# Two convolution layers with group statistics: the chunks of x for the moments come two in one transfer

## The chip, the cores and the metric

The kernel runs on one core of one Trainium2 chip. The metric is the device time of one execution in microseconds (us), lower is better. A difference of 0.5% is about what a measurement of this kernel can tell from no change.

## The reference, cut to what matters

```python
x = random.normal((8, 8, 1024, 1024), float32)       # images, channels, rows, columns

def gn(v, G=4, eps=1e-5):                            # per image, per group of 2 channels
    g = v.reshape(B, G, C // G, H, W)
    m = mean(g, axis=(2, 3, 4)); s = var(g, axis=(2, 3, 4))
    return ((g - m) / sqrt(s + eps)).reshape(v.shape)

def conv(v, weight, bias):                           # 3x3, stride 1, padding 1, 8 channels to 8
    return conv_general_dilated(v, weight, ...) + bias[None, :, None, None]

x = x + conv(gn(x), L0_weight, L0_bias)              # layer 0, its result is y
x = x + conv(gn(x), L1_weight, L1_bias)              # layer 1
```

Each layer needs the mean and variance of a whole image before the first convolution of that image can begin.

## The kernel before, in words

An image is worked off in T = 64 tasks per layer. One task is 128 partitions x 1024 float32 of output (512 KB) and takes 48 matmuls of 64 x 512. A task of layer 0 with step t needs the input groups t and t + 1 of x; a task of layer 1 goes through y from the last step to the first. The mean and the variance are folded into the weights and the bias, and each input group is split into two float16 halves before the matmuls: ScalarE writes the high half (L356, `split_high`), VectorE the low half (L667, `split_low`). ScalarE also moves each result out of PSUM (L392, `evacuate`).

**Order of the tasks.** `schedule` writes one list by hand. First the 64 tasks of layer 0 of image 0; then 6 of image 1; then, for each image b from 1 to 7, 58 pairs, pair p being task `(1, b-1, 63-p)` at the even place 2p and task `(0, b, p+6)` at the odd place 2p + 1. Each engine walks through this list in its own program, and the programs meet only through semaphores. At place n, ScalarE evacuates task n and then makes the high half for task n + 3 (`LOOK = 3`). VectorE, at place n, takes the moments of y if the task is of layer 0 (L679), then gathers the chunks of that place (L528), then makes the low half for task n + 3 (L667), in this order.

**The moments of x.** They come from a second copy of x, `x_rows`, read in 64 chunks of 128 partitions x 1024 float32 (512 KB) per image. `gather` takes two `bn_stats` over a chunk and counts `chunk_done` up by one. The chunks of image 0 come ahead of all else, through eight buffers (`FIRST_RING`), which are the slots 0 to 7 of `y_cache`. Those of the later images come through four buffers (`RING`), the last four slots of `y_cache`. In the first 64 tasks two chunks of image 1 belong to each of the places 0 to 7 and one to each of the places 8 to 55. In the pairs of image b the chunks of image b + 1 belong to the even places of p = 3 to 53: two where p is divisible by 4, one elsewhere. The last image has no chunks beside it.

**SyncE's queue.** SyncE issues every load in the order of the task list: for place n first the group of x (`load_x`, L299, two buffers) or of y (`load_y`, L310, two buffers; the 26 last groups of y stay in `y_cache` and need no load), then the chunks of that place (`load_chunk`, L293). It waits in this order too. The wait of a group of x is for the low half of the group that had its buffer, two groups earlier. The wait of chunk i is for the gather of chunk i - 4:

```python
elif index >= RING:
    sp.wait_ge(chunk_done, CHUNKS * image + index - RING + 1)
```

GpSimd issues the stores of y (L746, steps below 38) and of the result (L743), and writes the padding into each group of x as soon as it has landed (L719), which ScalarE waits for.

Of the kernel before, what the change touches and what calls it, by code (L numbers as in the profile page):

```python
# [13 lines left out]
P = 128  # L14
# [3 lines left out]
LANES = 2  # L18
# [6 lines left out]
RING = 4  # L25
FIRST_RING = 8
CHUNKS = 64
CACHED = 26
# [93 lines left out]
def conv_preact_program(nc, x, x_rows, band, delta, bias, ones, mask, own_mask, pad_mask, out, out_edge):  # L122
    B, IN_GROUPS = x.shape[0], x.shape[1]
    T = IN_GROUPS - 1
    SEAM = T - CACHED
    W = LANES * PAIRS
# [8 lines left out]
    def new_groups(k):  # L135

        if k.layer == 0:
            return (0, 1) if k.step == 0 else (k.step + 1,)
        return (T, T - 1) if k.step == T - 1 else (k.step,)

    def place(layer, image, g):

        return IN_GROUPS * image + (g if layer == 0 else T - g)
# [7 lines left out]
    def cached(layer, g):  # L151
        return layer == 1 and g > SEAM


    def load_place(image, g):
        return (SEAM + 1) * image + SEAM - g

    def load_owner(at):
        image, n = divmod(at, SEAM + 1)
        return image, SEAM - n  # L160
# [5 lines left out]
    with ExitStack() as ctx:  # L166
        def sb(name, shape, dt):
            return ctx.enter_context(nc.sbuf_tensor(name, shape, dt))

        def sem(name):  # L170
            return ctx.enter_context(nc.semaphore(name))
# [5 lines left out]
        y_cache = sb("y_cache", [P, CACHED, LANES, PAIRS], F32)  # L177
# [5 lines left out]
        x_moments = sb("x_moments", [P, CHUNKS * 12], F32)  # L183
# [42 lines left out]
        scale_step = sem("scale_step")  # L226
        x_loaded = [sem(f"x_loaded{s}") for s in range(2)]
        y_loaded = [sem(f"y_loaded{s}") for s in range(2)]
        first_loaded = [sem(f"first_loaded{s}") for s in range(FIRST_RING)]
        chunk_loaded = [sem(f"chunk_loaded{s}") for s in range(RING)]  # L230
        chunk_done = sem("chunk_done")
        padded = sem("padded")
        high_done = [sem(f"high_done{l}") for l in range(2)]
# [21 lines left out]

        def chunk_place(image, index):

            if image == 0:
                s = index % FIRST_RING
                return y_cache[:, s, :, :], first_loaded[s], index // FIRST_RING  # L260
            n = CHUNKS * (image - 1) + index
            s = n % RING
            return y_cache[:, CACHED - RING + s, :, :], chunk_loaded[s], n // RING

        def source(layer, image, g):
            if layer == 0:
# [10 lines left out]

        @block.sync
        def _(sp):
            def load_chunk(image, index):  # L280
                buffer, signal, use = chunk_place(image, index)
                if image == 0:
                    if index >= FIRST_RING:
                        sp.wait_ge(chunk_done, index - FIRST_RING + 1)
                elif index >= RING:
                    sp.wait_ge(chunk_done, CHUNKS * image + index - RING + 1)
                elif image >= 2:

                    step = T - RING + (CHUNKS * (image - 1) + index) % RING
                    sp.wait_ge(low_done[1], place(1, image - 2, step + 1) + 1)  # L290
                    if step == T - 1:
                        sp.wait_ge(y_end_stored, 16 * (image - 1))
                sp.dma_start(buffer, x_rows[image, index, :, :].rearrange("p (l n) -> p l n", l=LANES)).then_inc(signal, 16)  # L293

            def load_x(image, g):
                at = place(0, image, g)
                if at >= 2:
                    sp.wait_ge(low_done[0], at - 1)
                sp.dma_start(x_in[:, at % 2, :, :], x[image, g, :, :, :]).then_inc(x_loaded[at % 2], 16)  # L299

            def load_y(image, g):
                at = load_place(image, g)
                if at >= 2:
                    before = load_owner(at - 2)
                    sp.wait_ge(low_done[1], place(1, *before) + 1)
                signal = y_loaded[at % 2]
                if g > 0:
                    n = SEAM * image + g - 1
                    sp.wait_ge(y_stored[n % 2], 16 * (n // 2 + 1))
                    sp.dma_start(y_in[:, at % 2, :, :], y[image, g - 1, :, :].rearrange("p (l n) -> p l n", l=LANES)  # L310
                                 ).then_inc(signal, 16)
                    return

                sp.wait_ge(y_end_stored, 16 * (image + 1))
                sp.dma_start(y_in[:, at % 2, 1, :], y_end[image, :, 0, :]).then_inc(signal, 16)
                sp.dma_start(y_in[HALF:P, at % 2, 0, :], y_end[image, 0:HALF, 1, :]).then_inc(signal, 16)
                sp.dma_start(y_in[0:HALF, at % 2, 0, :], y_end[image, HALF:P, 1, :]).then_inc(signal, 16)

            for index in range(CHUNKS):
                load_chunk(0, index)  # L320
            for n, k in enumerate(tasks):
                for g in new_groups(k):
                    if k.layer == 0:
                        load_x(k.image, g)
                    elif not cached(1, g):
                        load_y(k.image, g)
                for image, index in chunks_at.get(n, ()):
                    load_chunk(image, index)

        @block.scalar  # L330
        def _(act):
# [165 lines left out]
        def _(dve):  # L497
# [23 lines left out]

            def gather(image, index):

                buffer, signal, use = chunk_place(image, index)
                dve.wait_ge(signal, 16 * (use + 1))
                for lane in range(LANES):
                    at = index * 12 + 6 * lane
                    last = nc.vector.bn_stats(x_moments[:, at:at + 6], buffer[:, lane, :])  # L528
                last.then_inc(chunk_done, 1)

            links = [0, 0]
# [150 lines left out]
            for index in range(CHUNKS // 2):  # L682
                gather(0, index)
            find_top()
            for index in range(CHUNKS // 2, CHUNKS):
                gather(0, index)
# [4 lines left out]
            for n, k in enumerate(tasks):  # L691
                if k.layer == 0:
                    moments_of_y(n, k)
                for image, index in chunks_at.get(n, ()):
                    gather(image, index)
                for item in early.get(n, ()):
                    chain_part(*item)
                for m in splits.get(n, ()):
                    split_low(tasks[m])
                for item in late.get(n, ()):  # L700
                    chain_part(*item)
# [121 lines left out]
def lay_input(x):  # L823

    import numpy as np

    B, _, H, W = x.shape
    steps = H // (4 * BANDS)
    xp = np.zeros((B, C, H + 4, W + 2), np.float32)
    xp[:, :, 1:H + 1, 1:W + 1] = x  # L830
    xp = xp.reshape(B, C, H // 4 + 1, 4, W // 2 + 1, 2)
    laid = np.empty((B, steps + 1, 2, 2, 4, C, LANES, W // 2 + 1), np.float32)
    for q in range(BANDS):
        laid[:, :, q % 2, :, :, :, q // 2, :] = xp[:, :, steps * q:steps * (q + 1) + 1].transpose(0, 2, 5, 3, 1, 4)
    return laid.reshape(B, steps + 1, P, LANES, W // 2 + 1)
# [40 lines left out]
```

## Time and profile before

| | |
|---|---|
| median of 3 runs | 3458.54 us (3448.04 to 3460.95) |
| profiled execution | 3448.99 us, span 3447.2 us |
| mean granted TensorE clock | 0.95 of full speed |
| busy share of the span | TensorE 84%, VectorE 78%, ScalarE 67%, GpSimd 24% |

Busy time is that of instructions on data; the issue of a transfer isn't counted. The span runs from the first instruction to the last; the profiled execution is 1.8 us longer than its span and lies 9.5 us under the median of the runs.

### The profile page before, as it was taken

To read this page: it belongs to the slowest core of one execution; us is meant where nothing else is said; L and a number is where in the kernel's file an instruction comes from. 1 tells how busy PE (TensorE), PEld (TensorE's weight loads), DVE (VectorE), ACT (ScalarE), POOL (GpSimd) and SP (SyncE) were. 2 spreads that over 40 slices of the span, in tenths; PEclk is the share of its full clock that TensorE was granted. 3 is DMA by queue.
4 is the path that set the end of the run, shared out by engine and by line. 5 is a ranking of instruction groups with operands and counts; after the bars stand their busy time and mean duration, and the time that the engine had idled before them with its cause. 6 is when DMAs were issued, how large, how long until landed. Compare 5 with 4: busy or idle time off the path is not lost.

```text
span 3447.2 us, 111813 instructions
## 1 busy us (share of the span) xinstructions
PE 2884.0 (84%) x50080; PEld 1539.2 (45%) x50080; DVE 2693.5 (78%) x3789; ACT 2311.5 (67%) x2097; POOL 824.7 (24%) x1893
## 2 busy tenths in 40 slices
PE   0356679898998989889898988989898989999886
PEld 0123345454544454444444454445454545555443
DVE  9467979798888878888897878889797987777432
ACT  0134557676777767777676767778576767887665
POOL 0011013222322222222232223222232223322221
PEclk9779989999999999999999999999899999999898
DMA  9479759998899969999899979999799988998386
GB/s 395 148 276 338 250 180 395 406 401 300 330 398 408 386 235 391 403 397 336 291 394 410 391 258 354 402 404 375 245 392 411 402 287 277 335 343 292 148 273 237
DMA packets 315218, 1145.68 MB, mean 332 GB/s; under 512 B 35696, under 2 KB 35952, under 8 KB 314736
## 3 DMA queue, kind: packets, MB, share of 16 engines
q1 hardware_dynamic: 194816, 705.26, 56.7%
q0 software_dynamic: 118912, 432.59, 31.2%
q8 instruction: 391, 6.41, 0.7%
q10 hardware_dynamic: 1008, 0.68, 0.1%
q14 instruction: 91, 0.75, 0.1%
HBM read 705.85 MB, written 432.54 MB: 330 GB/s over the span
## 4 chain that ended last, share of the span: by engine, by line
DMA 39%; DVE 29%; PE 18%; ACT 7%; issue 2%; POOL 1%; SPq 0%; ACTq 0%; DVEq 0%; POOLq 0%
DMA x_in<-x 35%; PE conv L459 18%; DVE split L667 14%; ACT split L356 6%; DVE x_moments L528 6%; DVE y_moments L679 5%; DMA y_in<-y 3%; POOL x_in L719 1%; DMA out<-o_out 1%; DVE mv_x L544 1%; ACT y_out L392 1%; DVE mv_y L548 1%; DMA y<-y_out 1%; ACT y_cache L392 0%; ACT o_out L392 0%
## 5 line engine op out<-in xcount | busy, mean ns | idle before, releaser
L459 PE MATMUL conv<-split,w_high 64*64 64x512 f16 x32768 | 2291.0, 389 | 339.8 <-ACT y_out L392 228.0
L459 PEld LDWEIGHTS conv<-split,w_high 64*64 64x64 f16 x32768 | 998.1, 109 | 1235.4 <-ACT y_out L392 296.6
L459 PE MATMUL conv<-split,w_low 64*64 64x512 f16 x16384 | 1299.8, 387 | 0.0
L667 DVE SCALAR_TENSOR_TENSOR split<-x_in,factor,split 128x1026 f16<-128x1026 f32 x520 | 665.3, 1281 | 460.1 <-ACT split L356 453.7
L356 ACT ACTIVATE split<-x_in,factor 128x1026 f16<-128x1026 f32 x520 | 596.0, 1148 | 604.2 <-POOL x_in L719 596.3
L392 ACT ACTIVATE o_out<-conv,shift,undo 128x1024 f32<-128x1024 f32 x504 | 603.9, 1198 | 194.9 <-PE conv L459 162.2
L459 PEld LDWEIGHTS conv<-split,w_low 64*64 64x64 f16 x16384 | 518.3, 109 | 422.9 <-issue 44.1
L528 DVE BATCH_NORM_STATS2 x_moments<-y_cache 128x6 f32<-128x512 f32 x1024 | 644.1, 679 | 8.4 <-DMA y_cache<-x_rows 7.6
L719 POOL TENSOR_TENSOR x_in<-x_in,pads 128x4 f32<-128x4 f32 x520 | 206.2, 397 | 1517.9 <-DMA x_in<-x 1465.2
L667 DVE SCALAR_TENSOR_TENSOR split<-y_in,factor,split 128x1024 f16<-128x1024 f32 x312 | 396.7, 1272 | 141.4 <-ACT split L356 141.1
L392 ACT ACTIVATE y_out<-conv,shift,undo 128x1024 f32<-128x1024 f32 x304 | 363.0, 1194 | 89.6 <-PE conv L459 61.5
L679 DVE BATCH_NORM_STATS2 y_moments<-y_out 128x6 f32<-128x512 f32 x608 | 389.2, 682 | 41.0 <-ACT y_out L392 40.5
L743 POOL DMA_DIRECT2D out<-o_out x512 | 290.2, 567 | 487.1 <-ACT o_out L392 472.4
L356 ACT ACTIVATE split<-y_in,factor 128x1024 f16<-128x1024 f32 x312 | 355.7, 1140 | 64.3 <-DMA y_in<-y 49.9
L667 DVE SCALAR_TENSOR_TENSOR split<-y_cache,factor,split 128x1024 f16<-128x1024 f32 x208 | 263.3, 1270 | 34.8 <-ACT split L356 34.8
L679 DVE BATCH_NORM_STATS2 y_moments<-y_cache 128x6 f32<-128x512 f32 x416 | 266.0, 681 | 18.1 <-ACT y_cache L392 17.7
L392 ACT ACTIVATE y_cache<-conv,shift,undo 128x1024 f32<-128x1024 f32 x208 | 248.5, 1195 | 43.0 <-PE conv L459 42.9
L746 POOL DMA_DIRECT2D y<-y_out x304 | 164.8, 542 | 452.5 <-ACT y_out L392 439.1
L356 ACT ACTIVATE split<-y_cache,factor 128x1024 f16<-128x1024 f32 x208 | 235.7, 1138 | 13.8 <-DVE w_low L646 13.8
L733 POOL COPY rim<-split 128x4 f16<-128x4 f16 x520 | 137.0, 264 | 87.1 <-DVE split L667 86.9
L420 PE MATMUL stat<-mv_x,ones_sb 128*128 128x4 f32 x16 | 4.5, 350 | 130.7 <-DVE mv_x L544 130.7
L356 ACT ACT_TABLE_LOAD x1 | 1.3, 1283 | 104.7 <-POOL x_in L724 104.7
(67 smaller groups left out, 362.6 us busy)
## 6 DMA issues: line engine op xcount, KB each, us to landing
x_in<-x SPq DMA_DIRECT2D x520, 513.0 KB, 6.8
y_cache<-x_rows SPq DMA_DIRECT2D x512, 512.0 KB, 8.1
out<-o_out POOLq DMA_DIRECT2D x512, 512.0 KB, 6.8
y<-y_out POOLq DMA_DIRECT2D x304, 512.0 KB, 7.1
y_in<-y SPq DMA_DIRECT2D x304, 512.0 KB, 6.7
y_end<-y_cache POOLq DMA_DIRECT2D x8, 512.0 KB, 5.9
y_in<-y_end SPq DMA_DIRECT2D x8, 256.0 KB, 2.9
y_in<-y_end SPq DMA_DIRECT2D x16, 128.0 KB, 4.2
```

Of the source, the lines that this page charges most:

```text
L356: nc.scalar.activation(half_of(l, b, g, 0), source(l, b, g), ACT.Identity, scale=factor[l][:, of:of + 1]).then_inc(high_done[l], 1)
L392: nc.scalar.activation(to, conv[:, n % 2, :, :], ACT.Identity, scale=undo[l][:, of:of + 1], bias=shift[l][:, of:of + 1]).then_inc(evac_don ...
L459: last = pe.matmul(conv[lane * HALF:(lane + 1) * HALF, n % 2, h, :], weights[l][ks, of, dg, dn, :], split[l][ks, slot, half, lane, dn:dn + ...
L528: last = nc.vector.bn_stats(x_moments[:, at:at + 6], buffer[:, lane, :])
L544: last = nc.vector.bn_aggr(mv_x[:, g, :], x_moments[:, g * size:(g + 1) * size])
L548: link(1, nc.vector.bn_aggr(mv_y[:, :], y_moments[:, :]))
L667: nc.vector.scalar_tensor_tensor(half_of(l, b, g, 1), source(l, b, g), factor[l][:, of:of + 1], half_of(l, b, g, 0), ALU.mult, ALU.subtrac ...
L679: last = nc.vector.bn_stats(y_moments[:, at:at + 6], src)
L719: ins = nc.gpsimd.tensor_tensor(ends, ends, pads[:, b % 2, 4 * variant:4 * variant + 4].rearrange("p (l e) -> p l e", l=LANES), ALU.add)
L733: nc.gpsimd.tensor_copy(rim[:, :, :, g, 0], split[1][:, at % RING, :, :, PAIRS]).then_inc(rim_taken, 1)
L743: pool.dma_start(out[b, t, :, :, :], o_out[:, m % 2, :, :]).then_inc(o_stored[m % 2], 16)
L746: pool.dma_start(y[b, t, :, :].rearrange("p (l n) -> p l n", l=LANES), y_out[:, m % 2, :, :]).then_inc(y_stored[m % 2], 16)
```

## The change

A transfer from `x_rows` now holds two chunks, 8192 bytes to each partition in place of 4096. `x_rows` is laid out for it, so that chunk pair j is one block of 128 rows of 2048 float32. The eight buffers of the start are used as four of double size, the four of the later images as two, each with one semaphore. SyncE issues the pair at the place of its even chunk, and waits for it on the gather of chunk i - 3 (i even, the second chunk of the pair that had the buffer), where chunk i waited on that of i - 4. VectorE gathers chunk by chunk at the same places as before.

```diff
-        first_loaded = [sem(f"first_loaded{s}") for s in range(FIRST_RING)]
-        chunk_loaded = [sem(f"chunk_loaded{s}") for s in range(RING)]
+        first_loaded = [sem(f"first_loaded{s}") for s in range(FIRST_RING // 2)]
+        chunk_loaded = [sem(f"chunk_loaded{s}") for s in range(RING // 2)]
...
             if image == 0:
                 s = index % FIRST_RING
-                return y_cache[:, s, :, :], first_loaded[s], index // FIRST_RING
+                return s, first_loaded[s // 2], index // FIRST_RING
             n = CHUNKS * (image - 1) + index
             s = n % RING
-            return y_cache[:, CACHED - RING + s, :, :], chunk_loaded[s], n // RING
+            return CACHED - RING + s, chunk_loaded[s // 2], n // RING
...
-            def load_chunk(image, index):
-                buffer, signal, use = chunk_place(image, index)
+            def load_chunks(image, index):
+                at, signal, use = chunk_place(image, index)
                 if image == 0:
                     if index >= FIRST_RING:
-                        sp.wait_ge(chunk_done, index - FIRST_RING + 1)
+                        sp.wait_ge(chunk_done, index - FIRST_RING + 2)
                 elif index >= RING:
-                    sp.wait_ge(chunk_done, CHUNKS * image + index - RING + 1)
+                    sp.wait_ge(chunk_done, CHUNKS * image + index - RING + 2)
                 elif image >= 2:
                     step = T - RING + (CHUNKS * (image - 1) + index) % RING
                     sp.wait_ge(low_done[1], place(1, image - 2, step + 1) + 1)
-                    if step == T - 1:
+                    if step == T - 2:
                         sp.wait_ge(y_end_stored, 16 * (image - 1))
-                sp.dma_start(buffer, x_rows[image, index, :, :].rearrange("p (l n) -> p l n", l=LANES)).then_inc(signal, 16)
+                sp.dma_start(y_cache[:, at:at + 2, :, :].rearrange("p s l n -> p (s l n)"),
+                             x_rows[image, index // 2, :, :]).then_inc(signal, 16)
...
-            for index in range(CHUNKS):
-                load_chunk(0, index)
+            for index in range(0, CHUNKS, 2):
+                load_chunks(0, index)
...
                 for image, index in chunks_at.get(n, ()):
-                    load_chunk(image, index)
+                    if index % 2 == 0:
+                        load_chunks(image, index)
...
-                buffer, signal, use = chunk_place(image, index)
+                slot, signal, use = chunk_place(image, index)
                 dve.wait_ge(signal, 16 * (use + 1))
                 for lane in range(LANES):
                     at = index * 12 + 6 * lane
-                    last = nc.vector.bn_stats(x_moments[:, at:at + 6], buffer[:, lane, :])
+                    last = nc.vector.bn_stats(x_moments[:, at:at + 6], y_cache[:, slot, lane, :])
...
-    arrays = {"x": lay_input(x), "x_rows": x.reshape(B, CHUNKS, P, W), "band": band, "delta": delta,
+    arrays = {"x": lay_input(x), "x_rows": x.reshape(B, CHUNKS // 2, P, 2 * W), "band": band, "delta": delta,
```

## Rows read from the trace of the kernel before

**Rows 1.** The page: busy share of each engine, and of the DMA engines in 40 slices.

```profile
PE 2884.0 (84%) x50080; PEld 1539.2 (45%) x50080; DVE 2693.5 (78%) x3789; ACT 2311.5 (67%) x2097; POOL 824.7 (24%) x1893
...
DMA  9479759998899969999899979999799988998386
```

**Rows 2.** The page: the chain that ended last, by line.

```profile
DMA x_in<-x 35%; PE conv L459 18%; DVE split L667 14%; ACT split L356 6%; DVE x_moments L528 6%; DVE y_moments L679 5%; DMA y_in<-y 3%; POOL x_in L719 1%; DMA out<-o_out 1%; DVE mv_x L544 1%; ACT y_out L392 1%; DVE mv_y L548 1%; DMA y<-y_out 1%; ACT y_cache L392 0%; ACT o_out L392 0%
```

**Rows 3.** Busy time by stretch: PE, PEld, DVE, ACT, POOL, clock, DMA share, GB/s.

```profile
650.00:700.00 50.00, 42.72 (x684) 20.54 (x680) 38.28 (x49) 32.23 (x30) 13.48 (x29) 0.86 1.03 415
...
950.00:1000.00 50.00, 46.55 (x852) 24.17 (x844) 45.38 (x58) 39.34 (x36) 15.95 (x35) 1.00 1.01 395
...
1100.00:1150.00 50.00, 48.13 (x884) 24.98 (x876) 44.37 (x57) 37.78 (x35) 11.87 (x27) 1.00 1.02 406
1150.00:1200.00 50.00, 46.31 (x820) 24.35 (x824) 44.78 (x57) 39.54 (x37) 10.39 (x27) 0.97 1.01 382
```

**Rows 4.** SyncE's own waits, whole span: us in total, times, longest.

```profile
SPq L293 <- DVE x_moments L528: 747.4, 401, 12.8
```

**Rows 5.** The page: issues of the chunks, KB each, median us to landing.

```profile
y_cache<-x_rows SPq DMA_DIRECT2D x512, 512.0 KB, 8.1
```

**Rows 6.** VectorE from the start: start us, us, instructions, idle before.

```profile
5.29 1.29 DVE L528 BATCH_NORM_STATS2 x_moments<-y_cache 128x6 f32<-128x512 f32 x2 [5.29 <-DMA y_cache<-x_rows]
```

**Rows 7.** The chain in order of time, 183 to 203 us: start, duration.

```profile
183.13 1.16 ACT split L356
...
186.79 2.38 DVE x_moments L528 x4
...
189.57 5.85 DMA x_in<-x
...
195.72 1.16 ACT split L356
...
199.38 1.20 DVE x_moments L528 x2
...
200.97 4.78 DMA x_in<-x
```

**Rows 8.** SyncE's issues, in order of time, near 188 us.

```profile
188.01 1.51 SPq L293 DMA_DIRECT2D y_cache<-x_rows  x2
```

**Rows 9.** The loads of x from 214 to 421 us.

```profile
L299 SPq DMA_DIRECT2D x_in<-x x47: 327/328/1556, 219.4 to 419.0; - x47
...
DMA to landing us min/median/max: 3.4/5.5/8.0
```

**Rows 10.** VectorE in the pairs of an image, 1115 to 1121 us.

```profile
1115.43 1.27 DVE L667 SCALAR_TENSOR_TENSOR split<-x_in,factor,split 128x1026 f16<-128x1026 f32 x1
1116.61 1.28 DVE L679 BATCH_NORM_STATS2 y_moments<-y_cache 128x6 f32<-128x512 f32 x2
1117.81 1.27 DVE L667 SCALAR_TENSOR_TENSOR split<-y_in,factor,split 128x1024 f16<-128x1024 f32 x1
1119.00 1.28 DVE L528 BATCH_NORM_STATS2 x_moments<-y_cache 128x6 f32<-128x512 f32 x2
```

**Rows 11.** SyncE's issues in the same stretch.

```profile
1116.73 0.33 SPq L299 DMA_DIRECT2D x_in<-x  x1
1119.11 0.33 SPq L310 DMA_DIRECT2D y_in<-y  x1
1120.31 0.33 SPq L293 DMA_DIRECT2D y_cache<-x_rows  x1
1121.67 0.33 SPq L299 DMA_DIRECT2D x_in<-x  x1
```

**Rows 12.** The chain in order of time, 1411 to 1453 us.

```profile
1424.42 11.23 DMA x_in<-x
...
1435.73 0.20 POOL x_in L719
...
1435.96 1.16 ACT split L356
...
1437.14 1.30 DVE split L667
...
1438.45 12.04 DMA x_in<-x
```

**Rows 13.** The loads of x from 900 to 1200 us.

```profile
L299 SPq DMA_DIRECT2D x_in<-x x51: 327/328/537, 900.5 to 1197.5; - x51
...
DMA to landing us min/median/max: 5.3/8.1/12.7
```

## The prediction, as it was recorded before the changed kernel ran

> **What bounds the kernel now.** I read the page's shares first, because they say whether one engine can be the bound by itself. None is at its end over the whole span, TensorE 84%, VectorE 78%, while the DMA digits stand at 9 in most slices [rows 1]. The chain that ended last settles it: the largest part, 35% of the span, is the load of a group of x, from its issue to its landing, and the steps behind it (low half, high half, moments) follow in the same list [rows 2]. So I asked the chain in order of time, and there the same loop appears in two shapes.
>
> In the first stage, while two chunks belong to each place, the loop is: high half, evacuation, moments of y, gather, then the load of x, which lands 5.85 us later, then the next high half. It takes 195.72 - 183.13 = 12.59 us and carries one task [rows 7]. That is 48 matmuls in 12.59 us, where the saturated stretches do one in under 3 us. The reader is to see why: the load of x needs nothing from the gather. It stands behind a chunk in SyncE's queue, and the chunk waits for that gather. A wait on the gather of place n-2 ahead of the load of x for place n+1 is thus already priced by the trace.
>
> In the pairs of the later images the loop is shorter in steps: load, padding, high half, low half, load, with no gather in it [rows 12]. A load of x feeds the task two pairs on, so one turn carries two pairs. The tail from landing to the next issue is 1438.45 - (1424.42 + 11.23) = 2.80 us. The chunk's wait is long in total, 747.4 us over 401 waits [rows 4], yet harmless here: the gather it waits for comes on VectorE just ahead of the low half that the next load of x waits for anyway. At 1120.3 the gather ends, the chunk goes at 1120.31, the low half follows, x goes at 1121.67 [rows 10, 11]. The DMA engines are full in this stretch (share 1.01 to 1.03) and move 382 to 415 GB/s [rows 3]. With 852 + 884 + 820 = 2556 matmuls in 150 us, or 96 to a pair, a pair takes 5.63 us [rows 3].
>
> **Part by part.** Removed: 256 of 512 issues of 0.33 us on SyncE [rows 5, 11]. SyncE is mostly waiting, so they are worth nothing in themselves. VectorE's gathers are the same instructions at the same places. The bytes are the same.
>
> Added: a wait. Before, chunk i waited for the gather of i-4; now the pair waits for that of i-3. In the pairs, four values of p carry five chunks. Before, chunk i - 4 lay three or four pairs back, so the wait ended on the gather at place 2p-6 or earlier, just ahead of the low half at 2p-6 that frees the buffer for x. Now I count the 30 waiting transfers of an image: for 18 of them i-3 lies only two pairs back, at place 2p-4; for the other 12, three. In those 18, SyncE holds the load of x for place 2p+1 (and the y behind it) past the moment when its buffer is free. In the first 64 tasks the places 8 to 11 still refer to the doubled gathers; from place 12 on every pair waits for place n-3 in place of n-4, and the load of x for n+1 is behind it.
>
> Moved: the second chunk of a pair is loaded earlier and stands with the first ahead of that same x in SyncE's queue, 1 MB where 0.5 MB stood. For the landing of x right behind 1 MB I use the double chunk of the first stage. The two chunks were issued in a row that starts at 188.01 [rows 8], and x, issued at 189.57, landed at 195.42 [rows 7]: 7.4 us for 1.5 MB. The issue of the second at about 189.19 is where the whole MB would now go, and x 0.38 us later, so x would land 7.4 - 0.4 = 7.0 us after its own issue, against 5.85 now. I call this L = 7.0. Its lower bound is 5.5, the median from 214 to 421 us [rows 9], if the longer transfer costs x nothing; its upper bound is 8.1, the median in the full stretches [rows 13], if the queues stay as full as now.
>
> *Start.* The first gather waits 5.29 us for 512 KB [rows 6]. Another 512 KB at about 400 GB/s adds 1.3 us, partly won back since the second chunk is then there: +1. Bounds 0 and 4.
>
> *Places 0 to 7.* The waits are the same, x stands behind 0.5 MB more: 8 turns x 1.1 us = +9. Bounds 0 and 13.
>
> *Places 8 to 55.* From 8 to 11 I take +3. From 12 on a turn carries two tasks. From a high half to the next issue of x, with one gather in it, are 200.97 - 195.72 = 5.25 us, landing to high half 0.30 us [rows 7]; the turn is 5.55 + L. With L = 7.0 in the 13 turns that still store y it is 12.55, and with 5.5 + 1.1 = 6.6 in the 9 turns without stores 12.15: together 163 + 109 = 272 us for 44 tasks. Now they take (419.0 - 219.4)/46 = 4.34 us each [rows 9], 191 us. Hence +81, and +84 with the places 8 to 11. Bounds: L = 5.5 throughout, 22 x 11.05 = 243, +52; L = 8.1, 22 x 13.65 = 300, +112.
>
> *The pairs, six images with chunks beside them.* The low half of x ends at 1116.70, the gather two places on at 1120.28 [rows 10]: 3.6 us later. With 0.4 us for SyncE, L = 7.0 and the tail of 2.8 us, one delayed turn from low half to low half is 13.8 us, where two pairs take 11.3 now. In eight pairs (ten chunks) three turns are delayed, at p = 6, 9 and 12 modulo 8. The longest path through them is two pairs at 5.63 and three delayed turns, 11.3 + 41.4 = 52.7 us, against 8 x 5.63 = 45.0: 7.7 us for three, 2.6 each. Of the 18 I leave out 2, which fall where both y is loaded and stored and a turn takes 1438.45 - 1424.42 = 14.0 us already [rows 12]. 16 x 2.6 x 6 = +250. Nothing gives it back: VectorE is busy 44 to 45 of 50 us there [rows 3], and a held x delays the whole order. Bounds: L = 5.5 makes the turn 12.3, the path 48.2, 1.1 each, +103; L = 8.1 gives 14.9, 56.0, 3.7 each, +352.
>
> Sum against the profiled execution: 3449 + 1 + 9 + 84 + 250 = 3793 us. Its base is 9.5 us under the median of the runs; I let that stand inside the range. Low bound 3449 + 155 = 3604, high bound 3449 + 4 + 13 + 112 + 352 = 3930.
>
> A rule that speaks against this: the Trainium skill, "DMA: Bandwidth & Descriptors", section "Bandwidth", says to batch transfers to 1 MiB or more for three quarters of the peak rate, and the section "Anatomy of one DMA" puts a fixed 2.0 us on each transfer. As an estimate by that page, a pair of chunks would save 2.0 us where nothing else is in flight, 512 us in all, and the sum would be 2937 us. The trace doesn't bear that out here, since in the pairs the engines are already at 1.01 to 1.03 with 512 KB [rows 3].
>
> **The rivals.**
> *The wait is hidden and the larger transfers run faster* (faster). The place is the full stretches, about 300 us in each of six images, 1800 us. Chunks are 1.25 of 4.25 transfers to a pair. If their bytes ran at the best rate seen, 415 GB/s, and not 399, that is 0.29 x 3.9% = 1.1%, 20 us; if all bytes did, 70 us. It decides only if a load of x has 4 us of slack; the chain with x back to back in it [rows 2, 12] says it has none. It gives about 3425 us. The batching rule of the Trainium skill, named above, is on this side.
> *The queue is elastic* (no change in the pairs). The landing of x is 8.1 us because the engines are full. If a later issue just meets a shorter queue and L falls to 4.5 us behind 1 MB, a delayed turn is 11.3 us, as long as now, and only the first stage pays: 3449 + 10 + about 40 = 3500. The minimum of 3.4 us [rows 9] shows that such landings exist, but not behind 1 MB.
> *The gather now waits for its data.* A pair is asked for three gathers ahead of its first use, over 11 us, and lands in about 8 [rows 5]. If the 1 MB took 13 us in the full stretches, 30 waits of 2 us for six images would come on top: 3793 + 360 = 4150.
> *The change does nothing* would need the waits not to move; they move in the code.
>
> **How the numbers follow.** The forecast as summed, chance 0.80; the elastic queue 0.10 (slower, though mildly); data late 0.03; hidden and even, within 0.5% (3441 to 3476), 0.04; faster by the larger transfers 0.03. The range runs from a little below the low bound, towards the elastic case, to the high bound: 3560 to 3930. Slower 0.93, same 0.04, faster 0.03. The bound for these is 0.5%, about what a measurement of this kernel tells from no change.
>
> **What would show it.** In the first stage, x issued right behind a chunk pair at the end of a gather, and a chain with gather, x, high half, evacuation, moments in turns of 12 to 12.6 us for two tasks, from about 215 us on, with places 12 to 55 taking about 270 us. In the pairs, x issued 0.4 us behind a pair of chunks 3.6 us or more after its low half, landing in about 7 us; SyncE's wait on the gathers in place of part of that on the low halves; gathers in the chain; the DMA share under 1, near 340 to 360 GB/s; TensorE idle for evacuations. The last image, without chunks, must be the same as before. I am wrong if the chunk waits end ahead of the low half, or if landings fall under 5.5 us once the engines are no longer full.

## The result, and the profile after

| | before | after |
|---|---|---|
| median | 3453.29 us (4 runs) | 3846.99 us (4 runs, 3838.51 to 3856.19) |
| profiled execution, span | 3448.99, 3447.2 us | 3856.19, 3854.4 us |
| mean granted TensorE clock | 0.950 | 0.905 |

The ratio is 1.114, 95% interval 1.110 to 1.118: 11.4% slower. The forecast was 3793 us, range 3560 to 3930, with a chance of 0.93 that the kernel gets slower. The medians lie 394 us apart. The two profiled executions lie 407 us apart, because the one after is the slowest of its four; the sum of the forecast had 344. The stages below are read from the profiled executions, so some 13 us of their differences are scatter between runs.

The page, busy shares and the DMA digits over 40 slices (answers to [rows 1]):

```profile
PE 3034.3 (79%) x50080; PEld 1581.8 (41%) x50080; DVE 2696.0 (70%) x3789; ACT 2311.4 (60%) x2097; POOL 766.3 (20%) x1893
...
DMA  9366548998789888899789987899878997898477
```

VectorE does the same work in the same busy time, 2696.0 against 2693.5 us. Every engine is busy for a smaller share of the span, and the DMA engines too: the change added waiting. TensorE alone also works longer, 3034.3 against 2884.0 us for the same 50080 matmuls, at a mean granted clock of 0.905 in place of 0.950. What that may be worth is taken up under the pairs.

The page, issues by kind, KB each and median us to landing (answers to [rows 5]):

```profile
x_in<-x SPq DMA_DIRECT2D x520, 513.0 KB, 7.2
y_cache<-x_rows SPq DMA_DIRECT2D x256, 1024.0 KB, 6.9
```

A pair of chunks lands in 6.9 us where a single took 8.1, so twice the bytes arrive sooner. That doesn't show that the larger transfer is the better one, as the DMA engines are less full now (below). In experiment 1, which has the waits of the changed kernel but transfers of 512 KB, a single lands in 5.9 us:

```profile
y_cache<-x_rows SPq DMA_DIRECT2D x512, 512.0 KB, 5.9
```

SyncE's own waits (answers to [rows 4]):

```profile
SPq L295 <- DVE x_moments L532: 1486.2, 238, 14.2
SPq L302 <- DVE split L671: 1123.7, 325, 26.8
```

The wait of the chunks for the gathers doubled, 747.4 to 1486.2 us, though there are half as many transfers. That is the queue in which the load of x stands.

**Where the time went.** VectorE sums up the moments of x once per image (`bn_aggr`), and the start of these instructions cuts the span into stages. Three of them in the kernel before:

```profile
425.99 3.65 DVE L544 BATCH_NORM_AGGREGATE mv_x<-x_moments 128x2 f32<-128x192 f32 x4
...
831.89 3.65 DVE L544 BATCH_NORM_AGGREGATE mv_x<-x_moments 128x2 f32<-128x192 f32 x4
...
2815.26 3.66 DVE L544 BATCH_NORM_AGGREGATE mv_x<-x_moments 128x2 f32<-128x192 f32 x4
```

and the same three after:

```profile
497.65 3.65 DVE L548 BATCH_NORM_AGGREGATE mv_x<-x_moments 128x2 f32<-128x192 f32 x4
...
963.37 3.65 DVE L548 BATCH_NORM_AGGREGATE mv_x<-x_moments 128x2 f32<-128x192 f32 x4
...
3222.46 3.65 DVE L548 BATCH_NORM_AGGREGATE mv_x<-x_moments 128x2 f32<-128x192 f32 x4
```

The first such instruction starts at 89.9 us before and at 89.2 us after. The table gives the stages in us; the same stages are given for the kernels of the experiments. "Rest" is the part from the last of these instructions to the end, in which no chunk is loaded.

| kernel | start | first stage | pairs, six images | rest | median of the runs |
|---|---|---|---|---|---|
| before | 89.9 | 336.1 | 2389.3 | 631.9 | 3453 |
| after | 89.2 | 408.4 | 2724.8 | 631.9 | 3847 |
| forecast of the difference | +1 | +93 | +250 | 0 | |
| measured | -0.7 | +72.4 | +335.5 | 0.0 | |

The 631.9 us without chunks beside them didn't move by a tenth. The loss lies only where chunks are loaded. (In the kernels of the experiments this part, whose code hardly differs, takes 631.0 to 637.0 us, so a few us in a stage mean nothing.)

**The first stage.** The chain in order of time, 235 to 249 us:

```profile
235.41 1.20 DVE x_moments L532 x2
...
236.63 0.33 SPq L295
...
237.00 6.15 DMA x_in<-x
...
243.45 1.16 ACT split L360
...
244.63 1.29 DVE split L671
245.92 1.20 DVE y_moments L683 x2
247.12 1.20 DVE x_moments L532 x2
...
248.33 0.33 SPq L295
...
248.70 6.15 DMA x_in<-x
```

This is the turn that the places 0 to 7 already had in the kernel before [rows 7], with one gather in it: gather, pair of chunks, x right behind it, landing, high half, low half, moments of y, gather. The prediction named an evacuation where the low half stands; no evacuation is on this chain. Nor was one before, where the row behind the high half at 183.13 [rows 7] is the low half:

```profile
184.31 1.29 DVE split L667
```

The turn takes 248.70 - 237.00 = 11.7 us for two tasks, where two tasks took 8.7.

**The pairs.** The chain from 1127 to 1186 us, four issues of x behind a pair of chunks:

```profile
1127.37 0.33 SPq L295
...
1127.74 9.45 DMA x_in<-x
...
1149.50 0.33 SPq L295
...
1149.87 9.49 DMA x_in<-x
...
1165.75 0.33 SPq L295
...
1166.12 8.17 DMA x_in<-x
...
1184.21 1.21 DVE x_moments L532 x2
...
1185.43 0.33 SPq L295
...
1185.81 11.05 DMA x_in<-x
```

1185.43 - 1127.37 = 58.1 us for eight pairs of tasks. The forecast was 52.7, and before it was 45.0. The path is three delayed turns and the time of two plain pairs, as drawn. A turn without its landing is 1165.75 - 1149.50 - 9.49 = 6.8 us, which is what the sum had (13.8 - 7.0). The three landings in it, 9.45, 9.49 and 8.17 us, are 27.1 us together in place of 3 x 7.0 = 21.0, and that is the difference, within 1 us.

This stretch is a dear one. I went through all loads of x with p = 6 to 53 in the six images, and call a load held if it starts more than 2 us behind the low half that frees its buffer. None is held before; after there are 108, the 18 to an image that the prediction counted. They start a median of 4.0 us behind that low half, as forecast (3.6 + 0.4), and land in a median of 8.1 us (6.1 to 11.3). By the ends of the gathers, averaged over the images, eight pairs lost 10.4 and 11.1 us at p = 8 to 24, only 5.8 at p = 24 to 32 and 7.9 and 7.4 at p = 32 to 48; 3.2 us more to an image went between its last gather and the first of the next. The loads of x from 1030 to 1400 us (answer to [rows 13]):

```profile
L302 SPq DMA_DIRECT2D x_in<-x x55: 327/328/939, 1030.8 to 1398.7; - x55
DMA to landing us min/median/max: 4.9/8.2/11.7
```

The median of all of them is 8.2 us although the engines are no longer full. Two stretches at the times of [rows 3], though not of the same tasks:

```profile
1100.00:1150.00 50.00, 38.89 (x640) 19.24 (x640) 36.76 (x47) 32.28 (x30) 13.13 (x31) 0.86 0.83 315
1150.00:1200.00 50.00, 37.36 (x628) 18.51 (x624) 32.75 (x42) 28.12 (x26) 9.43 (x25) 0.92 0.90 325
```

**TensorE's clock.** A part of that first turn is TensorE: from 1139.78 us on the chain has 43 matmuls in 4.76 us, 111 ns each. The first of them in TensorE's order of time:

```profile
1139.78 1.07 PE L463 MATMUL conv<-split,w_high 64*64 64x512 f16 x8 [5.19 <-ACT y_out L396]
```

Three short stretches around it (TensorE's busy time comes first, its clock third from the end):

```profile
1130.00:1134.00 4.00, 4.00 (x84) 2.13 (x76) 3.47 (x5) 0.65 (x1) 0.00 (x0) 1.00 0.93 303
1140.00:1142.00 2.00, 2.00 (x24) 0.82 (x20) 2.00 (x3) 2.00 (x3) 0.74 (x2) 0.50 0.72 178
1146.00:1150.00 4.00, 4.00 (x84) 2.03 (x76) 3.92 (x6) 3.40 (x4) 2.42 (x4) 1.00 0.48 186
```

TensorE ran 84 matmuls in 4 us at the full clock (2.4 GHz) and then sat idle for 5.19 us. It waited for an evacuation, which stands behind the high half of the late x in ScalarE's program. Then it ran at 0.50 (1.2 GHz) before the full clock came back. So here the wait for x also made the matmuls behind it slower. Along the chain through the pairs, matmuls at this half rate fill some 281 us after, against 92 us before and 106 us with the moved wait alone (experiment 9). How much of the loss that is worth isn't shown; no run holds the clock fixed.

### The profile page after: what moved, and what is told of

It reads as the page before. It is cut to its first block, busy times and chain, and to the rows that moved or that the text cites. A ratio compares the mean times of both kernels' runs of the same rounds, so it can differ in the third digit from the quotient of the medians.

```text
span 3854.4 us, 111557 instructions
## 1 busy us (share of the span) xinstructions
PE 3034.3 (79%) x50080; PEld 1581.8 (41%) x50080; DVE 2696.0 (70%) x3789; ACT 2311.4 (60%) x2097; POOL 766.3 (20%) x1893
## 4 chain that ended last, share of the span: by engine, by line
DMA 35%; DVE 28%; PE 21%; ACT 8%; issue 3%; SPq 1%; POOL 1%; ACTq 0%; DVEq 0%; POOLq 0%
DMA x_in<-x 32%; PE conv L463 20%; DVE split L671 12%; DVE y_moments L683 6%; DVE x_moments L532 6%; ACT split L360 4%; DMA y_in<-y 2%; ACT y_out L396 2%; ACT y_cache L396 1%; DMA out<-o_out 1%; SPq L295 1%; POOL x_in L723 1%; DVE mv_x L548 1%; DVE mv_y L552 1%; ACT o_out L396 0%
## 5 line engine op out<-in xcount | busy, mean ns | idle before, releaser
L463 PE MATMUL conv<-split,w_high 64*64 64x512 f16 x32768 | 2395.7, 404 | 601.7 <-ACT y_out L396 381.3
L463 PEld LDWEIGHTS conv<-split,w_high 64*64 64x64 f16 x32768 | 1027.0, 113 | 1561.4 <-ACT y_out L396 433.8
L463 PE MATMUL conv<-split,w_low 64*64 64x512 f16 x16384 | 1353.6, 402 | 0.0
L463 PEld LDWEIGHTS conv<-split,w_low 64*64 64x64 f16 x16384 | 532.7, 113 | 465.1 <-issue 110.0
L723 POOL TENSOR_TENSOR x_in<-x_in,pads 128x4 f32<-128x4 f32 x520 | 143.5, 276 | 1752.8 <-DMA x_in<-x 1699.3
```

Source lines behind the costliest of these rows:

```text
L463: last = pe.matmul(conv[lane * HALF:(lane + 1) * HALF, n % 2, h, :], weights[l][ks, of, dg, dn, :], split[l][ks, slot, half, lane, dn:dn + ...
L723: ins = nc.gpsimd.tensor_tensor(ends, ends, pads[:, b % 2, 4 * variant:4 * variant + 4].rearrange("p (l e) -> p l e", l=LANES), ALU.add)
```

## The experiments

There are two theories. The *queue* theory says that the wait, moved one gather later, holds the load of x behind it in SyncE's queue. The *size* theory says that the megabyte costs, as one large transfer or as bytes ahead of x.

**1. Two transfers of 512 KB in place of one.** The places and SyncE's waits are those of the changed kernel. The two share a semaphore, and VectorE waits for both.

```diff
-                sp.dma_start(y_cache[:, at:at + 2, :, :]..., x_rows[image, index // 2, :, :]).then_inc(signal, 16)
+                for half in range(2):
+                    sp.dma_start(y_cache[:, at + half, :, :], x_rows[image, index + half, :, :]...).then_inc(signal, 16)
```

> The changed kernel with its waits and places kept (pair issued at the even chunk's place, after the gather of chunk i-3), but the pair as two transfers of 512 KB issued one right behind the other. The queue theory (SyncE holds the load of x behind a wait that ends one gather later) expects the time of the changed kernel, 3847 us, within 20 us, and turns of 11.7 us for two tasks in the first stage as in the changed kernel. The size theory (one transfer of 1 MB, 8192 bytes to a partition, is what costs) expects about 3450 to 3550 us. The mixed theory expects something in between in proportion.

Measured: 3882.91 us, 1.124 (1.120 to 1.127) of before. The loss is all there without any large transfer, and 36 us more, over the 20 us that the queue theory allowed. The size of one transfer is not the cause. The 36 us are not shown to be the speed of larger transfers either: with two issues ahead of it a held load of x starts 5.2 us behind its low half and not 4.0, and then lands sooner, in 7.5 us and not 8.1. In the profiled executions the first stage is 18 us longer than in the changed kernel (426.2) and the pairs are 7 us shorter (2717.7).

**2. Three pair buffers.**

```diff
-                    sp.wait_ge(chunk_done, CHUNKS * image + index - RING + 2)
+                    sp.wait_ge(chunk_done, CHUNKS * image + index - DEEP + 2)     # DEEP = 6, two more slots
```

> The changed kernel with three pair buffers in place of two (two more slots behind the cache of y), so that a pair waits for the gather of chunk i-5. Transfers stay at 1 MB and stay at their place in SyncE's queue. The queue theory expects the loss gone in the pairs (no wait ends later than the low half that frees the buffer of x) and a gain at the places 0 to 7, where the wait moves from place n-2 to n-3 (a turn carries two tasks, about 45 us less): 3390 to 3450 us. The theory that 1 MB ahead of x in the queue costs 1 us or more per turn expects 3550 to 3650 us. The theory that the larger transfer is slower by itself expects over 3700 us.

Measured: 3425.22 us, 0.991 (0.988 to 0.994). SyncE's waits:

```profile
SPq L304 <- DVE split L673: 1957.3, 498, 26.8
...
SPq L297 <- DVE x_moments L534: 117.5, 41, 9.0
```

Of 1486.2 us behind the gathers 117.5 are left, and the time is below that of the kernel before. The first stage takes 307.0 us and the pairs 2400.7, against 336.1 and 2389.3: the gain is the first stage's, the pairs are 11 us over before.

**3. The pair at the place of its odd chunk.**

```diff
-                    if index % 2 == 0:
-                        load_chunks(image, index)
+                    if index % 2 == 1:
+                        load_chunks(image, index - 1)
```

> The changed kernel with the pair of 1 MB issued at the place of its odd chunk in place of its even one; the wait is still for the gather of chunk i-3, but now at the place where the kernel before waited for the same gather. The queue theory expects 3445 to 3480 us, the loss of 394 us gone but for the places 0 to 7, where nothing moves. The theory that 1 MB ahead of x costs expects 3550 to 3650 us, as x still follows behind the 1 MB. If the chunk now comes too late for its gather, VectorE waits for the chunks in the profile and the time stays over 3500 us.

Measured: 3497.78 us, 1.012 (1.009 to 1.015). The same wait on the same gather, one line of SyncE's program later, gives back 349 of 394 us. It is 18 us over the range that the queue theory had (3445 to 3480). What stays, 47 us, is a loss without the moved wait. It lies in the first stage (350.2 us, +14) and the pairs (2410.3, +21); the rest is 4 us over, which chunks can't explain.

**4. Three buffers of x beside the changed kernel.**

```diff
-                if at >= 2:
-                    sp.wait_ge(low_done[0], at - 1)
+                if at >= XB:                                                      # XB = 3
+                    sp.wait_ge(low_done[0], at - XB + 1)
```

> The changed kernel with three buffers for the groups of x in place of two. The queue theory expects little: SyncE still holds the load of x behind the gather two places on, in the 18 of 30 transfers of an image, though the buffer has long been free; 3780 to 3850 us. The theory that the changed kernel is slow because two buffers of x are too few for a landing time of 7 to 8 us expects at least half of the loss back, under 3650 us.

Measured: 3819.44 us, 1.105 (1.102 to 1.108). That is 28 us of the 394 back, less than a third buffer gives the kernel before (experiment 8). A free buffer is of little use to a load that isn't issued.

**5. Every chunk one gather later,** all transfers of 512 KB.

```diff
-                    sp.wait_ge(chunk_done, CHUNKS * image + index - RING + 1)
+                    more = 2 if image >= 2 or index >= 20 else 1
+                    sp.wait_ge(chunk_done, CHUNKS * image + index - RING + more)
```

> The kernel before with transfers of 512 KB at their places, and only the wait of each chunk one gather later (i-3 in place of i-4), for all chunks of images 2 to 7 and for those of image 1 from place 12 on. No transfer grows. The queue theory expects more loss than the changed kernel, as now 36 values of p of an image and not 18 have their wait on the gather two pairs on: on the longest path two delayed turns of about 15.3 us (3.6 + 0.4 + 8.5 + 2.8) to four pairs, 30.6 against 22.5 us, about 100 us per image, 600 us in all, and about 60 us in the first stage: 4000 to 4150 us. The size theory expects 3450 us, since every transfer is that of before.

Measured: 3791.62 us, 1.097 (1.093 to 1.101). One number in a wait makes a loss of 339 us. But it is smaller than expected (4000 to 4150 us), and smaller than the changed kernel's, with twice as many late waits. The chain from 1109 to 1137 us shows a part of the reason:

```profile
1109.50 8.07 DMA x_in<-x
...
1124.32 6.02 DMA x_in<-x
...
1137.10 6.51 DMA x_in<-x
```

Turn follows turn, 14.8 and 12.8 us, and x lands in 6 to 8 us behind 0.5 MB, where I had put 8.5 us into the turn. So what stands ahead of x seems to count, once x is late; experiments 9 and 10 test that. Two such turns are still 27.6 us where four pairs took 22.5, which would be more than the 292 us that the pairs lost (2681.8), so the expectation was too high in something else as well.

**6. Six single buffers.** Before, with `DEEP = 6` for `RING` as in experiment 2.

> The kernel before with six buffers of 512 KB for the chunks in place of four (the same two more slots as in the kernel with three pairs). If the gain of that kernel over before is the wait that moved away, this one gains as much or more: places 0 to 7 wait for place n-3 in place of n-2, 3380 to 3430 us. If the larger transfer is worth something in itself, this one is slower than the kernel with three pairs (3425 us) by 20 us or more.

Measured: 3389.18 us, 0.982 (0.980 to 0.985), first stage 297.2, pairs 2370.8. The gain of experiment 2 needs no pairs; with them it is 36 us smaller. SyncE's waits on the gathers fall from 747.4 to 112.5 us.

**7. Experiment 3 with two transfers of 512 KB back to back.**

> The kernel with the pair issued at the place of its odd chunk (3498 us), with two transfers of 512 KB, issued back to back, in place of one of 1 MB. If the remaining 47 us over before come from one large transfer standing ahead of x, this gives back part of it, 3450 to 3480 us. If they come from 1 MB in the queue at once, whichever way it is cut, it stays at 3490 to 3520 us, with the extra time in the first stage (places 0 to 7) and spread thin over the images.

Measured: 3525.68 us, 1.022 (1.019 to 1.024). The 47 us become 73, over the range that either case had. That the megabyte is one transfer isn't what costs. Whether the cost is 1 MB in the queue at once isn't separated from two smaller changes: the even chunk of a pair is issued later than before in experiments 3 and 7, and VectorE waits 11.4 and 18.8 us for chunks that haven't landed, against 7.6 before.

**8. Three buffers of x in the kernel before** (the edit of experiment 4).

> The kernel before with three buffers for the groups of x, chunks untouched. It measures how much slack the load of x lacks where no chunk's wait is late. The queue theory: the load of x stands behind the chunk's wait for the gather of place 2p-6, which ends only 1.3 us ahead of the low half that it waited for, so little is won where chunks are loaded; 0 to 2% in all, 3380 to 3450 us. If a buffer of x were the bound in the pairs by itself, it should win 3% or more.

Measured: 3418.27 us, 0.991 (0.989 to 0.993): 1%, as the queue theory had it.

**9. The moved wait alone.**

```diff
+                    more = 2 if index % 2 == 0 and (image >= 2 or index >= 16) else 1
-                    sp.wait_ge(chunk_done, CHUNKS * image + index - RING + 1)
+                    sp.wait_ge(chunk_done, CHUNKS * image + index - RING + more)
```

> The kernel before with every transfer of 512 KB at its own place; only the even chunks wait one gather later (i-3), in images 2 to 7 and from place 8 on of image 1, the odd ones as before. The moved wait of the changed kernel by itself, without anything else ahead of x. With 0.5 MB ahead of x I expect L = 7.0 in the delayed turns (the kernel with every chunk later shows 6.0 to 8.1), 13.8 us a turn and 7.7 us per eight pairs as in the prediction: +250 us for the pairs at most, +50 to 60 in the first stage, 3700 to 3760 us. If the wait were the whole cause, the time is that of the changed kernel, 3847 us; if the megabyte ahead of x were the larger part, under 3600 us.

Measured: 3680.47 us, 1.068 (1.066 to 1.070); first stage 385.1 (+49), pairs 2569.1 (+180). It is 20 us under the expected range. The moved wait by itself is 232 us, of the 394 of the whole change.

**10. The same wait, but x issued ahead of the megabyte.**

```diff
+                if held and (n < 8 or k.layer == 0):
+                    held.pop()()                          # issues the pair, after this place's load of x
...
-                        load_chunks(image, index)
+                        held.append(load_chunks(image, index))      # waits now, issues later
```

> The changed kernel (pairs of 1 MB, wait for the gather of i-3 at the even chunk's place) with the order of the two issues behind the wait turned round: SyncE waits at the same place, then issues the load of x of the next odd place (in the first stage, of the next place), and only then the 1 MB. The moved wait stays, the megabyte is no longer ahead of x. If landing behind the megabyte is what made the pairs cost more than forecast, x lands in 6 to 7.5 us and the time is 3650 to 3760 us; if not, 3830 to 3850 us.

Measured: 3622.72 us, 1.050 (1.048 to 1.052); first stage 368.9, pairs 2534.6 (+145). All transfers and the wait are those of the changed kernel, and two neighbouring issues behind it are swapped (so the pair now also stands behind the wait of x for its buffer): 224 us less, 27 below the expected range.

Against before the four cases are: wait alone +232, 1 MB at once but no later wait +47, both +394, both with x ahead +175. The last is less than the wait alone, since x then has not even 0.5 MB ahead of it. The held loads of x, taken as above from each trace, with the loss of the pairs in the profiled executions:

| kernel | held loads | start behind the low half, median us | landing, median us | pairs, us |
|---|---|---|---|---|
| after | 108 | 4.0 | 8.1 | +335 |
| wait alone (9) | 108 | 4.0 | 6.6 | +180 |
| x ahead (10) | 108 | 3.6 | 5.3 | +145 |

The same 108 loads are held by about the same time in all three, and the loss grows with the landing.

**11. Six single buffers and three of x.**

> The kernel before with six single buffers of 512 KB for the chunks and three buffers for the groups of x. Both take waits away ahead of the load of x, so the gains of 62 us (six singles) and 33 us (three of x) should add in part: 3330 to 3380 us. If the DMA engines are the bound in the pairs once the waits are gone, it stays at 3380 to 3390 us.

Measured: 3338.85 us, 0.968 (0.966 to 0.970), the best of all. The gains add up: 63 and 34 us apart, 109 together. The 12 us over their sum are little more than a measurement can tell.

## Why the prediction was right, and where its sizes were off

*The bound and the mechanism.* The load of x has no slack, and a wait in front of it in SyncE's queue is paid for. Shown: experiments 5 and 9 make a loss of 339 and 232 us with one number of a wait; 2 and 3 take it away with the megabyte kept; 4 shows that it is the issue that is late and not the buffer. The loop of the first stage was misread in one step, the evacuation for the low half; its times were taken from the rows, so the sum isn't touched.

*Start.* +1 forecast, -0.7 measured in the profiled executions. The first gather starts later with the larger transfer, at 6.95 against 5.29 us, and VectorE loses nothing by the end.

*Places 0 to 7, +9.* Not there. The landing was taken as 7.0 us behind the megabyte; it stayed at 5.8 to 6.2 us; the chain of after at 186.54:

```profile
186.54 5.82 DMA x_in<-x
```

In the kernel before it was 5.85 [rows 7]. The 7.4 us from the first issue to the landing had held a wait of SyncE between the two chunks, not only the bytes.

*Places 8 to 55, +84.* 72.4 us for the whole first stage. The turn was put 0.9 us too long, 12.55 for 11.7, again by the landing, 7.0 us for 6.15. (The lower bound of this term leaves out the 3 us of the places 8 to 11; nothing hangs on it.)

*The pairs, +250.* The step that was mis-sized. 335.5 us were measured. The count of 18 delayed turns and the hold of 4.0 us came true, and the path of three turns and two plain pairs holds in the stretch shown; the landing in it is a median of 8.1 us and not 7.0. I carried a landing over from a stage in which the engines are half idle to one in which stores, y and x share them. The upper bound of 8.1 us, from [rows 13], gave +352, which is near what came. With the moved wait alone x lands in 6.6 us, for which the same formula gives a turn of 13.4 us and +208; 180 were measured. So the formula is near at both landings and somewhat dear at each, and it misses where the loss falls: the two turns of an image that it left out are not free (5.8 us at p = 24 to 32), and p = 8 to 24 costs more than its 7.7. It also leaves out TensorE, whose clock fell after such a wait. The other 155 of the 335 us come with the megabyte ahead of x, and most of them only because x is already late: the megabyte costs 21 us in the pairs where x is not held (experiment 3). The two errors, first stage 21 too high and pairs 86 too low, partly cancel; that the total came as near as it did owes something to this.

*The rivals.* The elastic queue fell: the DMA share went down to 0.83 and 0.90 and x didn't land in 4.5 us. A gain by faster transfers is at most the 36 us between experiment 1 and the changed kernel, an order too small, and even these are in part the second issue. By the rule on batches in the Trainium skill, "DMA: Bandwidth & Descriptors", section "Bandwidth", larger transfers come nearer to the peak rate. The 36 us agree in sign, while experiments 2 and 6 go the other way by as much. They are far from the 512 us estimated from the fixed 2.0 us of that page's "Anatomy of one DMA", which is given there for transfers issued from GpSimd; these are issued by SyncE and overlap with others. The rival of gathers that wait for their data fell too: such waits are 8.8 us in all after, 7.6 before.

*Still open.* Why a landing behind 1 MB takes 8.1 us in the pairs and 6.15 in the first stage isn't shown in its parts; that other transfers share the engines is argued from the GB/s of the stretches, and no run here took the stores away. Nor is it shown how the 155 us split between the 1.5 us of longer landing and TensorE's lower clock, and why the wait and the megabyte together cost more than the sum of the two.

## What to carry to other kernels

When transfers are merged, write down for each queue what waits are merged with them. A pair waits for the later of two buffers at the place of the earlier transfer, and all that stands behind it in that queue waits too. Put a merged transfer at the place where its later wait was, or give it one more buffer, or issue the urgent small load ahead of it. And price a landing from rows of the very stage in which it will happen.

## What the runs showed that I had not expected

Two causes of 232 and 47 us apart made 394 together. What stands ahead of a load in the queue cost little while the load was issued early enough, and much once it was late. Six single buffers of the moments, which feed nothing urgent, are worth 1.8%, because they take their waits out of the way of x; with a third buffer of x the gain is 3.2%. In that kernel x lands later, not sooner, and the kernel is still the fastest; its loads of x from 1036 to 1330 us:

```profile
DMA to landing us min/median/max: 3.7/10.1/16.5
```
